# Attention's output projection moved behind the expert stages, with its turned input kept in DRAM

## The edit

Between attention and W1/W2 only the turning is left: the 16 turned blocks of attention's output are copied by VectorE into one tile `aot` and stored to DRAM (`aot_d`) in four pieces during W1/W2's first four chunks. Of the 36 blocks of `xg`, 16 are turned before W1/W2 and 20 beside its first ten pairs. Wo is cast to bf16 in DRAM during attention (`wo_b`). In half two of W3, after the first stage, the turned blocks and half of Wo are loaded; each block's first 512 columns are projected four blocks ahead of its combination, in PSUM bank 7, and W3 uses the other seven banks. The other 512 columns are projected after the last W3 matmul. VectorE adds the projection to x, which is now loaded where `res_d` was.

```diff
 def combine_at(tb):
-    return 12 + tb * 10
+    return 16 + tb * 10
+def project_at(tb):
+    return combine_at(tb) - 4
 # SyncE
-    xw loads of x, res_d stores, three loads of xg blocks for each projected block
+            for j in range(NBLK):          # 8 buffers xgr, j >= 5 also waits for p_aot, j - 4
                 load_rows(j)
+                if c < 4:
+                    e.wait_ge(v_aot, NB)
+                    e.dma_start(aot_d[:, c * 4096:(c + 1) * 4096],
+                                aot[:, c * 4096:(c + 1) * 4096]).then_inc(d_ast, 16)
 # GpSimd
-            e.wait_ge(p_wo, 2 * NB)
-            e.wait_ge(p_xg, NBLK)
+            e.wait_ge(p_aot, NB)
             for c in range(1, HCH):        # loads of w12
 # TensorE
-            for b in range(NB): turn block b; rows_out(b - 1); turn_rows of 2 or 3 blocks
+            for k in range(NB):
+                turn_heads(k)
+                if k == 3:
+                    e.wait_ge(v_ao, 4 * NB)
+                if k >= 4:
+                    turn_rows(k - 4)
+            n_x = NB - 4
+            while n_x < NX1:               # NX1 = 16
+                turn_rows(n_x)
+                n_x += 1
             for n in range(NPAIRS):
+                while n_x < min(NX1 + 2 * (n + 1), NBLK):
+                    turn_rows(n_x)
+                    n_x += 1
+            def rows_out(b, n):
+                if n == 0:
+                    e.wait_ge(d_aor[b % 8], 16 * (b // 8 + 1))
+                    if b == 0:
+                        e.wait_ge(d_wo[0], 16)
+                        e.wait_ge(v_y, NG * NBLK)
+                    else:
+                        e.wait_ge(v_wo, b)
+                    o = 7 * 512
+                else:
+                    if b == 0:
+                        e.wait_ge(d_wo[1], 16)
+                        e.wait_ge(v_wo, NB)
+                        e.wait_ge(v_y, NUNIT)
+                    if b >= 8:
+                        e.wait_ge(v_wo, NB + b - 7)
+                    o = (b % 8) * 512
+                for hp in range(NHP):
+                    r = e.matmul(pp[:, o:o + 512], aor[:, b * D + hp * 128:b * D + (hp + 1) * 128],
+                                 wo[n][:, hp * 512:(hp + 1) * 512], start=hp == 0, stop=hp == NHP - 1)
+                r.then_inc(p_wo, 1)
-                            bank = u % 8
+                            bank = (u - NG * NBLK) % 7 if h else u % 8
+                            if s > NG and n_o < NB and (s - NG - 1) * NBLK + i >= project_at(n_o):
+                                rows_out(n_o, 0)
+                                n_o += 1
+            for b in range(NB):
+                rows_out(b, 1)
 # ScalarE's DMA queue
                 if s == NG + 1:
+                    wo[0] <- wo_b[0]; load_heads(0..2)
+                if s == NG + 2:
+                    load_heads(3..7)
                 if s == 2 * NG - 1:
+                    wo[1] <- wo_b[1]
-                        rb2 <- res_d
+                        rb2 <- x_in
                         out_half(n_out)
                         if n_out + 2 < NB:
                             res_half(n_out + 2)
+                        if n_out >= 2 and n_out + 6 < NB:
+                            load_heads(n_out + 6)
 # VectorE
-            rs = xw + projection, for 16 blocks of 2 x 512 columns
+            for k in range(NB):
+                b = AORD[k]
+                e.tensor_copy(aot[:, b * D:(b + 1) * D], pp[...]).then_inc(v_aot, 1)
+            def add_rows(tb, n):           # r is rb (n = 0) or rb2 (n = 1)
+                e.tensor_tensor(r[:], r[:], pp[:, o:o + 512], ALU.add).then_inc(v_wo, 1)
+            for tb in range(8):
+                add_rows(tb, 1)
             for tb in range(NB):
+                if 8 <= tb + 4 < NB:
+                    add_rows(tb + 4, 1)
+                e.wait_ge(v_wo, NB + tb + 1)
                 e.wait_ge(d_g2[p], 32 * (tb // 8 + 1))
                 ... combine block tb in ya2, yb2, rb2
```

More of the change, by code:

```diff
@@ L63 @@
 A_END = 212800
-A_XW = (201216, 205312, 180736, 184832)
-A_RES = 188928
-A_AOT = 197120
+A_AOT = 164352
 NXT = 6
@@ L76 @@
 A_HQ = (106496, 200704, 204800)
-A_CMB = 157696
+A_XGR = (106496, 108544, 110592, 197120, 199168)
+AORD = ORDER[3:12] + ORDER[0:3] + ORDER[12:16]
+NXG = 8
+NX1 = 16
 def n_ch(p):
@@ L160, in build_nc @@
     wv_l = dt("wv_l", [128, 8192], F32, kind="ExternalInput").ap()
-    wo_r = dt("wo_r", [NHP, 128, 1024], F32, kind="ExternalInput").ap()
+    wo_l = dt("wo_l", [2, 128, NHP * 512], F32, kind="ExternalInput").ap()
     wg_r = dt("wg_r", [128, 64], F32, kind="ExternalInput").ap()
@@ L173, in build_nc @@
     y_d = [dt(f"y_d{h}", [SLOTS, 512], F32).ap() for h in range(2)]
-    res_d = dt("res_d", [T, D], F32).ap()
+    aot_d = dt("aot_d", [128, NB * D], BF16).ap()
+    wo_b = dt("wo_b", [2, 128, NHP * 512], BF16).ap()
     qk1_d = dt("qk1_d", [128, NH, T], BF16).ap()
@@ L215, in build_nc @@
         wqk = [at(f"wqk{i}", [128, 8192], BF16, (A_W, A_WQ1)[i]) for i in range(2)]
-        wo = [at(f"wo{i}", [128, D], BF16, A_W + i * 2048) for i in range(NHP)]
         pt = [at(f"pt{i}", [128, 512], BF16, A_PT + i * 1024) for i in range(NPT)]
@@ L227, in build_nc @@
         tab = at("tab", [128, 40], I32, A_KEEP + 640)
[L228 to L231, removed]
+        aot = at("aot", [128, NB * D], BF16, A_AOT)
+        xgr = [at(f"xgr{i}", [128, D], BF16, (A_XGR + tuple(A_AO + b * 2048 for b in AORD[0:3]))[i])
+               for i in range(NXG)]
         xgT = at("xgT", [128, KC * SLOTS], BF16, A_XG)
@@ L242, in build_nc @@
         yac = at("yac", [128, NBLK * 512], F32, A_XG)
[L243 to L248, removed]
+        wo = [at(f"wo{i}", [128, NHP * 512], BF16, (A_HR, A_W3[0][0])[i]) for i in range(2)]
+        ya = [at(f"ya{i}", [128, 512], F32, A_HR + 8192 + i * 2048) for i in range(2)]
+        yb = [at(f"yb{i}", [128, 512], F32, A_HR + 12288 + i * 2048) for i in range(2)]
+        rb = [at(f"rb{i}", [128, 512], F32, A_HR + 16384 + i * 2048) for i in range(2)]
+        aor = at("aor", [128, NB * D], BF16, A_HR + 20480)
+        ya2 = [at(f"yat{i}", [128, 512], F32, A_W3[1][0] + i * 2048) for i in range(8)]
+        yb2 = [at(f"ybt{i}", [128, 512], F32, A_W3[1][2] + i * 2048) for i in range(8)]
+        rb2 = [at(f"rbt{i}", [128, 512], F32, A_W3[0][1] + i * 2048) for i in range(8)]
         pp = en(nc.psum_tensor("pp", [128, 4096], F32))
@@ L259, in build_nc @@
         d_st, d_k1, d_q1 = [sem(f"d_st{i}") for i in range(2)], sem("d_k1"), [sem(f"d_q1{i}") for i in range(2)]
-        d_wo, d_zero, d_scat = sem("d_wo"), sem("d_zero"), sem("d_scat")
-        d_xgr = [sem(f"d_xgr{r}") for r in range(8)]
+        d_wob, d_zero, d_scat = [sem(f"d_wob{i}") for i in range(2)], sem("d_zero"), sem("d_scat")
+        d_xgr = [sem(f"d_xgr{r}") for r in range(NXG)]
         v_hl = sem("v_hl")
-        d_xw = [sem(f"d_xw{i}") for i in range(4)]
-        d_res = (sem("d_res0"), sem("d_res1"))
+        d_ast, d_wo = sem("d_ast"), [sem(f"d_wo{i}") for i in range(2)]
+        d_aor = [sem(f"d_aor{i}") for i in range(8)]
         d_w12 = (sem("d_w120"), sem("d_w121"))
@@ L285, in build_nc @@
         v_rps, v_rp, v_mx, v_nm, v_ao = sem("v_rps"), sem("v_rp"), sem("v_mx"), sem("v_nm"), sem("v_ao")
-        a_qt, a_v, a_ex, a_aot = sem("a_qt"), sem("a_v"), sem("a_ex"), sem("a_aot")
+        a_qt, a_v, a_ex, v_aot = sem("a_qt"), sem("a_v"), sem("a_ex"), sem("v_aot")
         p_xg, a_xg = sem("p_xg"), sem("a_xg")
@@ L358, in _ @@
                 load_q1(p)
-                if p == 8:
-                    for b in range(2):
-                        e.dma_start(xw[b][:], x_in[b * 128:(b + 1) * 128, :]).then_inc(d_xw[b], 16)
             e.wait_ge(p_pv, N_GR)
             e.wait_ge(d_scat, 16 * 2 * NB)
-            e.wait_ge(v_ao, 4 * NB)
-            for b in range(2, 4):
-                e.dma_start(xw[b][:], x_in[b * 128:(b + 1) * 128, :]).then_inc(d_xw[b], 16)
             def load_rows(j):
[L370 to L374, removed]
-                load_rows(j)
[L376 to L384, removed]
+                if j >= NXG:
+                    e.wait_ge(p_xg, j - NXG + 1)
+                elif j >= 5:
+                    e.wait_ge(p_aot, j - 4)
+                e.dma_start(xgr[j % NXG][:], xg[j * 128:(j + 1) * 128, :]).then_inc(d_xgr[j % NXG], 16)
+            for j in range(NBLK):
+                load_rows(j)
             for c in range(HCH - NR):
@@ L503, in _ @@
                 if p == NB + 2:
-                    e.wait_ge(p_v, NB)
-                    for i in range(NHP):
-                        e.dma_start(wo[i][:], wo_r[i]).then_inc(d_wo, 16)
+                    for i in range(2):
+                        e.dma_start(wo_b[i], wo_l[i]).then_inc(d_wob[i], 16)
                 if NB + 6 <= p < NB + 9:
@@ L520, in _ @@
                     e.dma_start(w12[c % 2][k][:], w12_l[c, k]).then_inc(d_w12[c % 2], 16)
-                if c == 4:
-                    for i in range(2):
```

(97 more changed lines are left out.)

## The computation

```
xn = layernorm(x)                                  # x: 8 x 2048 x 1024
q, k, v = heads(xn @ Wq.T), heads(xn @ Wk.T), heads(xn @ Wv.T)   # 16 heads of 64, q and k rotated
a = concat(softmax(causal(q @ k.T / 8)) @ v)       # 2048 x 1024
att = a @ Wo.T                                     # Wo: 1024 x 1024
g = softmax over the top 2 of xn @ Wg.T            # 8 experts
ffn = sum over e of g[e] * ((silu(xn @ W1[e].T) * (xn @ W2[e].T)) @ W3[e].T)   # hidden 2730
return x + att + ffn
```

## The kernel as it stood

| what | before |
|---|---|
| time, median of 3 runs | 2038.36 us (2034.33 to 2038.56) |
| the profiled execution: time, span | 2037.96 us, 2036.2 us |
| granted TensorE clock of the cores, mean | 0.960 to 0.964 |
| TensorE busy (PE) | 1803.0 us, 89% |
| VectorE busy (DVE) | 1106.2 us, 54% |
| ScalarE busy (ACT) | 733.7 us, 36% |
| GpSimd busy (POOL) | 263.3 us, 13% |
| DMA | 364.93 MB, mean 179 GB/s |

### Profiler output for the unedited kernel

The page is one execution under the profiler, slowest core; times in us unless marked ns, Lnnn a source line. Parts: engine busy times, 40 slices in busy tenths (PEclk is TensorE's granted clock), DMA queues, the critical chain, the costliest instruction groups (busy, mean ns, idle before and its releaser), DMA issues.

```text
span 2036.2 us, 46292 instructions; the slowest of 8 cores (2018.9 to 2036.2 us)
## 1 busy us (share of the span) xinstructions
PE 1803.0 (89%) x18393; PEld 1316.6 (65%) x18393; DVE 1106.2 (54%) x2125; ACT 733.7 (36%) x1434; POOL 263.3 (13%) x358
## 2 busy tenths in 40 slices
PE   3999798899899988999999999999999999878850
PEld 2554345677677645889998999999997443433320
DVE  5978867798999822222222222222225876776744
ACT  1552216799788845232333333333332000000000
POOL 3001033200100000103010101011100000011106
PEclk8999999999999989999999999999999999999985
DMA  7659756567869587898988888886863678988999
GB/s 165 128 104 145 225 130 140 121 113 127 134 109 132 106 250 256 151 161 149 170 146 169 149 171 152 168 157 119 140 131 120 225 250 283 328 275 271 308 305 288
DMA packets 126095, 364.93 MB, mean 179 GB/s; under 512 B 21312, under 2 KB 44352, under 8 KB 118848
## 3 DMA queue, kind: packets, MB, share of 16 engines
q0 software_dynamic: 39568, 172.09, 48.4%
q1 hardware_dynamic: 61696, 111.23, 17.8%
q10 hardware_dynamic: 24624, 78.65, 11.3%
HBM read 430.10 MB, written 122.68 MB: 271 GB/s over the span
## 4 chain that ended last, share of the span: by engine, by line
PE 66%; DMA 17%; DVE 9%; issue 4%; ACT 3%; POOL 1%; ACTq 0%; another core or an unknown queue 0%; SPq 0%; DVEq 0%; POOLq 0%
PE pp L844 20%; PE pp L887 7%; PE pp L848 7%; DMA hq<-hid_d 7%; DMA hid_d<-hst 5%; PE pp L611 5%; PE pp L712 5%; PE pp L663 4%; DVE cmx L1284 3%; PE pp L891 3%; PE pp L693 3%; PE pp L777 2%; PE pp L649 2%; PE pp L824 1%; PE pp L566 1%
## 5 line engine op out<-in xcount | busy, mean ns | idle before, releaser
L844 PE MATMUL pp<-w,xgT 128*128 x4928 | 562.6, 270 | 1.0 <-DVE rs L1342 1.0
L844 PEld LDWEIGHTS pp<-w,xgT 128*128 128x128 bf16 x4928 | 468.4, 98 | 42.6 <-issue 1.5
L1354 DVE TENSOR_TENSOR hid<-sil,pp 128x250 bf16<-128x250 f32 x396 | 163.7, 417 | 575.5 <-ACT sil L1033 575.4
L1284 DVE TENSOR_REDUCE cmx<-pp 128x1 f32<-128x512 f32 (+3 forms) x640 | 352.5, 603 | 62.8 <-PE pp L663 44.6
L992 ACT ACTIVATE pt<-pp 128x512 bf16<-128x512 f32 (+3 forms) x640 | 305.3, 531 | 47.2 <-PE pp L712 28.1
L1033 ACT ACTIVATE sil<-pp 128x250 f32<-128x250 f32 x396 | 149.5, 383 | 420.9 <-PE pp L844 329.3
L1380 DVE TENSOR_TENSOR yac<-yac,pp 128x512 f32<-128x512 f32 x360 | 238.7, 685 | 96.4 <-PE pp L887 75.3
L887 PE MATMUL pp<-w,hq 128*128 x896 | 211.1, 396 | 41.9 <-DMA hq<-hid_d 39.4
L712 PE MATMUL pp<-qa,ka 128*128 128x128 bf16 x2176 | 226.1, 221 | 12.4 <-ACT qa L977 8.5
L663 PE MATMUL pp<-ka,qa 128*128 128x512 bf16 (+3 forms) x640 | 219.2, 355 | 19.9 <-DVE cmx L1284 14.8
L712 PEld LDWEIGHTS pp<-qa,ka 128*128 128x128 bf16 x2176 | 158.9, 99 | 62.8 <-ACT qa L977 14.5
(11 more groups left out here) (176 smaller groups left out, 1943.2 us busy)
## 6 DMA issues: line engine op xcount, KB each, us to landing
w<-w_l POOLq DMA_DIRECT2D x176, 500.0 KB, 17.0
w_b<-w_l POOLq DMA_DIRECT2D x44, 1024.0 KB, 9.8
w<-w_b ACTq DMA_DIRECT2D x41, 1024.0 KB
hq<-hid_d SPq DMA_DIRECT2D x72, 512.0 KB
y_d<-yac ACTq DMA_DIRECT2D x18, 1024.0 KB, 19.2
hid_d<-hst SPq DMA_DIRECT2D x64, 256.0 KB, 11.5
xg<-zt SPq DMA_DIRECT2D x36, 256.0 KB, 4.3
xgr<-xg SPq DMA_DIRECT2D x36, 256.0 KB, 9.6
```

The costliest lines, as they stand in the source:

```text
L844: r = e.matmul(pp[:, po:po + 2 * HC], xgT[:, xo:xo + 128], w12[c % 2][k][:, bass.ds(v, 2 * HC)], start=k == 0, stop=k == KC - 1)
L1284: e.reduce_max(cm_hc[:, p % 4, h ^ 1, c:c + 1], pp[:, o:o + w], axis=AX.X).then_inc(v_mx, 1)
L1354: e.tensor_tensor(hid[n % 4][:].rearrange("p (j s) -> p j s", j=2)[:, 0:w, 0:HC], sil[n % 2][:].rearrange("p (j s) -> p j s", j=2)[:, 0:w, ...
```

## Forecast, written ahead of the run

The prediction took TensorE to bound the stretch between attention and W1/W2, and transfers to bound half two of W3. Its terms, -47 + 23 + 3 + 6 = -15 us, gave 2023 us, range 2002 to 2043.

## On the chip

Faster: a run takes 0.94% less time than it did.

| what | before | after |
|---|---|---|
| time, median | 2037.33 us (15 runs) | 2017.05 us (15 runs) |
| ratio, 95% interval | | 0.9906 [0.9884, 0.9928] |
| profiled execution: time, span | 2037.96, 2036.2 us | 2009.37, 2007.1 us |
| PE, DVE, ACT busy | 1803.0, 1106.2, 733.7 us | 1790.4, 1115.6, 719.2 us |
| DMA | 364.93 MB | 358.64 MB |

The changed kernel is faster by 0.94%, about 20 us on medians. One execution before (2166.21 us) and three after (2107.78, 2170.05 and 2226.28 us) ran with a die at a lower clock; such executions, of which other groups have some too, are left out of every ratio but not of the medians.

The account below looks back on a forecast made before the run.

Parts of the forecast that it names:

- "TensorE is the limit": Between attention and W1/W2, about 717 to 816 us: TensorE bounds the stretch, sixteen projection matmuls taking 3.45 us; 55 us leave.
- 47 us from the front: Between attention and W1/W2: 256 projections, 55 us, leave and 8 us are given back, so the stretch saves 47 us.
- 3 for the stores of turned rows: In W1/W2: the four stores of turned rows cost 3 us.
- The 8 us given back: Between attention and W1/W2: row copies, the 8 row buffers and a few stalls show more without matmuls between, 8 us.
- Half two of W3, 23 us more: Half two of W3: transfers bound it, 6.3 MB added is 21 us, matmuls mostly fall into waits; 23 us with small stalls.
- Tail, 6 us more: Tail: late matmuls fit ahead of and beside the gathers; x reloads have some 10 us, a store took 9.8; 6 us more.
- The total, -15 us: Whole kernel: -47 + 23 + 3 + 6 = -15 us, 2023 us; faster 0.74.

## Afterwards

### Why the prediction was nearly right in its sum, and wrong about what bound the front

The main cause of the measured 20 us is that two loads left the stretch between attention and W1/W2 together: 55 us of projection matmuls, and about 16 MB of traffic (14 blocks of x read and 16 blocks of projected rows written, 0.52 MB each). Each alone was a limit. On the kernel before, with 7/8 of the matmuls left out, the stretch fell from 104.7 us by 11.8 us and the kernel took 0.9957 of its time; with 14 MB left out it fell by 0.6 us; with both left out it fell by 37.9 us and the kernel took 0.9811 of its time, 38 us less. The change takes both away. It shortens this stretch by 71.9 us, lengthens W1/W2 by 27.7 us, as more than half of the experts' rows are now turned there, and gives back 17.3 us in half two of W3. From attention's end to W3's begin it gains 44.2 us; how the part of it above 37.9 comes about, no run separated.

- **"TensorE is the limit" in the stretch before W1/W2: this step failed.** TensorE was the higher of two limits, but only some 12 us above the other. The prediction read the 3.45 us of matmuls in each round of the chain and passed over the DMA share, 0.97 at 314 GB/s from 745 to 800 us. Had the matmuls moved and the bytes stayed, the forecast of 47 us would have been four times too high: the kernel before with 7/8 of the matmuls left out gained 12. That the forecast fits is luck in this respect: the change happened to take the bytes away too, and the prediction gave no reason why that mattered. The Trainium skill, "Perfetto Trace Analysis", section "Engine Utilization", gives 358 GB/s as a core's share of the memory bandwidth on trn2 when both cores of a pair use it, and takes it as the 100% mark. Here the stretch showed 314 GB/s, and 325 with the matmuls out, 88 and 91% of that figure, with the DMA engines busy 0.97 and 0.99 of the time.
- **47 us from the front, less 3 for the stores of turned rows: 44; measured 44.2.** The size is right, the parts are not. The 8 us given back were put down to copies and buffers. The trace shows waits for the rows of the experts instead: TensorE's turning matmuls waited 22.4 us for them in the mean of the cores, and 9.1 before. About 10 of the 22.4 us go back to the weights of W1/W2's second chunk, which the kernel before loads only when all rows are turned and the changed kernel loads beside the rows. With these loads held back again, the row loads landed in 4.6 us and not 14.8 and the waits fell to 11.9 us, but a wait of 15.1 us for the weights came in their place, and the kernel took 0.9912 of the time before, as the change does with 0.9906. That 20 of the 36 blocks would be turned within W1/W2, and cost time there, is in no term of the sum. What the four stores cost was not measured by itself.
- **Half two of W3, 23 us more; measured 17.3.** The forecast mechanism was that transfers bound it and the matmuls fall mostly into waits. With 24 of the 27.6 us of matmuls left out, the changed kernel took 0.9914 of the time before, no less than with them (0.9906), so they do hide. With 5.5 of the 6.3 added MB left out it took 0.9892, and its last five stages of W3 200.0 us, against 206.8 with the matmuls left out on the same chip: the bytes cost more than the matmuls, but the ratios are too close to say how much. The term was mis-sized, by 6 us as the stages have it, and that size itself is not firm: two kernels that differ from the one before only ahead of W1/W2, and in reading x in place of the stored rows, took 191.3 and 186.6 us for these stages on other chips, and not 196.3.
- **Tail, 6 us more; measured 0.9.** The mechanism named, a reload of x that has only four combinations of time, is there: two such reloads stand in the last chain, at 10.83 and 12.84 us, and VectorE waited 8.6 us for them. The late matmuls fitted in ahead of the gathers, as forecast: the first combination came 17 us after the last W3 matmul before and after. What the 6 us left out is that GpSimd issues the 32 gathers of the tail one by one, from 1983.3 to 2027.5 us before, so that the second eight combinations had to wait for them anyway; after the change it takes 45.6 us for them and not 44.1. That the reloads mostly hide beside the gathers is how the trace reads; no run tested it.
- **The total, -15 us; measured -20.** On the stages of the profiled executions the gain is 26.5 us, and the misses of half two and the tail, 5.7 and 5.1 us, make up the difference to 15. Between 26.5 and 20 lies that the profiled execution of the changed kernel was the fastest of its 15.

### What to carry to other kernels

Before moving work out of a stretch, read both its busiest engine and its DMA share. In this kernel both stood near the top: taking away either alone gave almost nothing (12 us and 1 us), and both together gave 38 us. Transfers moved into a later stretch can cost there nearly what their bytes take, if the DMA engines are busy 0.9 of it already (17 us here for 6.3 MB and the matmuls beside them). And a wait that is removed by holding back another transfer can come back as a wait for that one, as it did here.

### What the runs showed of the hardware

- The savings were far from additive: 11.8 and 0.6 us alone, 37.9 together. With both gone ScalarE's copies were busy 39.15 us of 42, so a third resource stood close behind the first two.
- A load's time from issue to landing followed what ran beside it: 256 KB of the experts' rows took 4.6 us (median of 36 loads) in the changed kernel with the next chunk's weights held back, 9.6 us in the kernel before, beside x and the projected rows, and 14.8 us in the changed kernel, beside those weights, 500 KB a load.
- A high DMA share is not a high rate: from 713 to 754 us of the changed kernel the DMA engines were busy 0.94 of the time at 199 GB/s, in the stretch between of the kernel before 0.97 at 314 GB/s.
- TensorE's granted clock was 0.78 of full speed, a mix of the two levels of 1.2 and 2.4 GHz, from 745 to 800 us with 7/8 of the projection's matmuls left out, where it was 1.00 before and TensorE had been busy 48 of 55 us. The Trainium skill, "Perfetto Trace Analysis", section "Matmul Optimizations", says that TensorE's power follows its use and asks for matmuls back to back in batches; the granted clock of these two kernels went that way, 1.00 against 0.78. It was not so in each case: with the bytes left out as well, the clock was 1.00 from 745 to 787 us with TensorE busy 26.55 of 42 us. A run that leaves matmuls out can therefore make the rest of them slower. As TensorE was busy only 31 of those 55 us, this does not explain the small gain.
- The kernel before had medians of 2037.3, 2029.3 and 2021.0 us in three groups of runs, a spread of 0.8%, nearly the size of the effect. In the last five stages of W3 the same 66 MB moved at 309 GB/s in the changed kernel's profile and at 320 GB/s on another chip with fewer matmuls. Times and stages taken on different chips can't settle differences of this size.
